# Router product turned round into column groups, masks of the first two batches shared by three engines, shared expert last in the last batch

## The diff under test

- Router: the weights, padded to 32 columns and in whole fp32, are now what is loaded into TensorE, and 128 tokens at a time stream through; the four blocks of 128 tokens fill four groups of 32 PSUM partitions. A batch needs 8 matmuls where the whole normalised activation is at hand (`landed`, as it came back from DRAM), and 16 in the batches that were turned by TensorE (high and low part). VectorE brings logits to the tokens by its transpose in blocks of 32x32, and the finished weights back in the same way; `weights_turn` and ScalarE's copy of it are gone. The store of the weights is four DMAs. `spread`, which overwrites `landed`, also waits for the router.
- Batches 0 and 1: the odd masks are a plain copy by ScalarE and a multiplication in place by GpSimd; the `at` remainders (`at_lo`) of those batches go to GpSimd. The first `x` is loaded in two halves, and the lows of most weight pieces go to GpSimd.
- Last batch: slot i takes the weights of expert i+1, the shared expert is slot 8; VectorE takes two of its `weigh` and two of its `split`.
- All tables of order and of PSUM banks are new; the start has 35 filler transposes in place of 79.

```diff
-    for s in range(SUBS):
-        ss = slice(s * P, (s + 1) * P)
-        dst = bk[:, s * 2 * E:(s + 1) * 2 * E]
...
-            nc.tensor.matmul(dst, XT[0][:, kc, ss],
-                             wr_parts[:, kc, :, :].rearrange("p t e -> p (t e)"),
-                             start=(s == 0 and kc == 0), stop=False, skip_group_check=True)
-            last = nc.tensor.matmul(dst[:, 0:E], XT[1][:, kc, ss], wr_parts[:, kc, 0, :],
-                                    start=False, stop=(kc == KC - 1), skip_group_check=True)
+    whole = [t.bitcast(f32) for t in (XT[0][:, :, :], XT[1][:, :, :])] if b in TURNED[1] else [None]
+    for n, src in enumerate(whole):
+        for kc in range(KC):
+            for s in range(SUBS):
+                rhs = landed[1][:, s, kc, :] if src is None else src[:, kc, s * P:(s + 1) * P]
+                last = nc.tensor.matmul(bk[RG * s:RG * s + RG, 0:P], wr[:, kc, :], rhs,
+                                        start=(n == 0 and kc == 0),
+                                        stop=(n == len(whole) - 1 and kc == KC - 1),
+                                        skip_group_check=True)
...
 elif name == "router":
-    nc.vector.tensor_reduce(
-        logit[:, :, :].rearrange("p s e -> p (s e)"),
-        bank[BANK["router", 0]][:, 0:SUBS * 2 * E].rearrange("p (s t e) -> p s e t", s=SUBS, t=2),
-        AX.X, ALU.add).then_inc(drained[BANK["router", 0]], 1)
+    nc.vector.transpose(logit[:, :, :].rearrange("p s e -> p (s e)"), bank[BANK["router", 0]][:, 0:P])\
+        .then_inc(drained[BANK["router", 0]], 1)
...
+    nc.vector.transpose(cw_t[:, :], cw[:, :, :].rearrange("p s e -> p (s e)")).then_inc(cw_turned, 1)
...
-elif name == "weights_turn":
-    pe.wait_ge(cw_ready, CW_READY["rank1", 0, b])
-    nc.tensor.transpose(bk[0:E * SUBS, 0:P], cw[:, :, :].rearrange("p e s -> p (e s)"), ident)\
-        .then_inc(filled, 1)
...
 elif name == "spread":
...
+    elif b > 0:
         wait_normal(dve, 1, b - 1)
+        wait_filled(dve, "router", 0, b - 1)
...
+elif name == "mask":          # ScalarE, then GpSimd; PE's values waits for `masked` as well
...
+    nc.scalar.activation(scores[:, i % SM, :, :].rearrange("p h q -> p (h q)"),
+                         bank[BANK["scores", i]][:, :], ACT.Copy)\
+        .then_inc(drained[BANK["scores", i]], 1)
...
+    nc.gpsimd.tensor_tensor(scores[:, i % SM, :, :], scores[:, i % SM, :, :],
+                            causal.unsqueeze(1).broadcast_to([P, 4, P]), ALU.mult).then_inc(masked, 1)
...
+def slot_weights(i, b):
+    return (i + 1) % SLOTS if b == B - 1 else i
```

## What the kernel has to compute

```python
q, k = elu(x @ Wq.T) + 1, elu(x @ Wk.T) + 1          # v = x @ Wv.T
num_i = q_i . sum_{j<=i} k_j v_j^T ;  den_i = q_i . sum_{j<=i} k_j
x = x + (num / den) @ Wo.T
scores = sigmoid(ln(x) @ gate_w.T)                    # (N, 8)
# two best of four groups by (scores + bias), then the 4 best experts in them
cw = 2.5 * chosen / sum(chosen)                       # (N, 8), 0 where not chosen
out = x + sum_e cw[:, e] * (silu(x @ Wg[e]) * (x @ Wu[e])) @ Wd[e] + shared(x)
```

## The kernel as it stood

| | |
|---|---|
| measured time | 1064.8 us |
| the profiled execution's own time | 1064.54 us |
| its span | 1062.7 us |
| TensorE (PE) busy | 1035.6 us, 97% |
| VectorE (DVE) busy | 857.4 us, 81% |
| GpSimd (POOL) busy | 515.6 us, 49% |
| ScalarE (ACT) busy | 421.1 us, 40% |
| one `mask` on VectorE, 128x512, mean of 256 | 679 ns |
| one `split` remainder on GpSimd, 128x512, mean of 144 | 1287 ns |
| one copy of 128x512 on ScalarE, mean of 144 | 627 ns |

### Its profile

The page is one execution under the profiler, slowest core; times in us unless marked ns, Lnnn a source line. Parts: engine busy times, 40 slices in busy tenths (PEclk is TensorE's granted clock), DMA queues, the critical chain, the costliest instruction groups (busy, mean ns, idle before and its releaser), DMA issues.

```text
span 1062.7 us, 22269 instructions
## 1 busy us (share of the span) xinstructions
PE 1035.6 (97%) x8481; PEld 878.6 (83%) x8481; DVE 857.4 (81%) x1856; ACT 421.1 (40%) x751; POOL 515.6 (49%) x423
## 2 busy tenths in 40 slices
PE   7899999999999999999999999999999999999998
PEld 6777888888788888878888887888878888888887
DVE  5999978798787979878798897879978798786553
ACT  5544342443435244352443434334342443431222
POOL 4223435535355463544635355463544645353556
PEclk9999999999999999999999999999999999999999
DMA  6001424444252453324434252453425444240512
GB/s 222 2 21 52 99 57 124 81 110 100 56 135 61 110 119 91 100 54 136 82 110 101 56 134 60 110 120 84 106 50 141 81 110 101 56 113 24 135 40 85
DMA packets 234889, 96.46 MB, mean 91 GB/s; under 512 B 161440, under 2 KB 217248, under 8 KB 234784
## 3 DMA queue, kind: packets, MB, share of 16 engines
q1 hardware_dynamic: 234784, 95.04, 35.5%
HBM read 66.57 MB, written 28.44 MB: 89 GB/s over the span
## 4 chain that ended last, share of the span: by engine, by line
PE 48%; DVE 9%; DMA 6%; issue 5%; POOL 4%; ACT 3%; SPq 1%; DVEq 0%; ACTq 0%; POOLq 0%
PE bank L918 30%; PE y_bank L918 11%; PE bank L1025 3%; DMA x_dram<-blocks 2%; PE bank L1039 2%; POOL h_lo L683 2%; DMA expo<-x_dram 2%; POOL et L679 1%; DVE stats L698 1%; ACT h_hi L637 1%; SPq L496 1%; DVE blocks L778 1%; PE bank L1012 1%; DMA cw_all<-cw_dram 1%; DVE et L895 1%
## 5 line engine op out<-in xcount | busy, mean ns | idle before, releaser
L683 POOL TENSOR_TENSOR h_lo<-et,h_hi 128x512 fp32r<-128x512 f32 x144 | 183.2, 1287 | 169.6 <-ACT h_hi L637 169.2
L918 PE MATMUL bank<-xt_hi,wg_hi 128*128 128x512 f32 x576 | 234.6, 407 | 0.5 <-DVE scores L805 0.3
L918 PE MATMUL bank<-xt_hi,wg_lo 128*128 128x512 f32 x576 | 228.9, 397 | 0.0
L918 PE MATMUL bank<-xt_lo,wg_hi 128*128 128x512 f32 x576 | 227.4, 395 | 0.0
L679 POOL TENSOR_TENSOR et<-et,cw_all 128x512 f32<-128x512 f32 x128 | 164.5, 1292 | 99.5 <-DVE et L901 66.1
L805 DVE TENSOR_TENSOR scores<-bank,cst 128x512 f32<-128x512 f32 x256 | 163.9, 679 | 25.4 <-PE bank L1025 20.5
L637 ACT ACTIVATE h_hi<-et 128x512 fp32r<-128x512 f32 x144 | 88.6, 627 | 212.7 <-POOL et L679 184.8
L918 PE MATMUL y_bank<-wd_hi,h_hi 128*128 128x256 f32 x576 | 164.8, 286 | 0.1
L895 DVE SCALAR_TENSOR_TENSOR et<-et,bank 128x512 f32<-128x512 f32 x144 | 97.0, 682 | 81.1 <-ACT et L628 79.7
L918 PE MATMUL y_bank<-wd_lo,h_hi 128*128 128x256 f32 x576 | 161.1, 280 | 0.0
L918 PE MATMUL y_bank<-wd_hi,h_lo 128*128 128x256 f32 x576 | 161.0, 280 | 0.0
(11 more groups left out here) (130 smaller groups left out, 1918.2 us busy)
## 6 DMA issues: line engine op xcount, KB each, us to landing
cw_all<-cw_dram SPq DMA_DIRECT2D x128, 256.0 KB, 3.7
x_dram<-blocks SPq DMA_DIRECT2D x112, 128.0 KB, 3.3
x_in<-in_x SPq DMA_DIRECT2D x16, 512.0 KB, 5.2
out_y<-x_mid SPq DMA_DIRECT2D x32, 256.0 KB, 3.8
num_t<-x_dram SPq DMA_DIRECT2D x15, 512.0 KB, 4.0
expo<-x_dram SPq DMA_DIRECT2D x13, 512.0 KB, 4.1
k_dram<-blocks SPq DMA_DIRECT2D x52, 96.0 KB, 2.7
k_tok<-k_dram SPq DMA_DIRECT2D x13, 384.0 KB, 3.4
```

Of the source, the lines that this page charges most:

```text
L683: nc.gpsimd.tensor_tensor(h_lo[:, i % HR, :], et[:, i % ET, :], h_hi[:, i % HR, :].bitcast(f32), ALU.subtract).then_inc(h_lo_done, 1)
L918: ins = nc.tensor.matmul(dst, l, r, start=first and n == 0, stop=last and n == 2, skip_group_check=shared)
```

## On the chip

The edit saved 2.9% of the run time.

The changed kernel took 1035.1 us (median of 4 runs, 1034.55 to 1036.0) against 1066.0 us beside it: ratio 0.9711, 95% interval 0.9692 to 0.973, about 31 us less. The prediction said 1035 us.

What follows compares the result with a forecast made beforehand. The prediction took TensorE to bound the equal steps and the end, and VectorE to be nearly full at the start. It summed 1064.8 - 24 - 6 = 1035 us, 8 times in 10 between 1027 and 1045.

Steps and rivals of the forecast that it cites:

- The router's block: Router in each batch: 16 short matmuls taking 1.78 us become eight taking 0.24 us, and a 0.11 us transpose goes.
- the dearer form with a high and a low part: Router in three turned batches: 16 matmuls of the new form taking 0.47 us, saving 1.3 us.
- as TensorE has no slack, all of this comes off the time: Router's TensorE saving in all batches shows fully in the time: about 13 x 1.65 + 3 x 1.4 = 26 us.
- The start: Opening batches: 16 masks of 679 ns, 11 us, leave the nearly full VectorE; estimated gain 6 us.
- The end: Last batch: the chain is almost wholly TensorE's products, so the order of the experts brings 0 to 1 us.
- Steps: Equal steps: router saving of 13 x 1.65 us, with 2 us in all taken back for waits.
- batches at the end: Router's share beyond the 13 batches: three batches at 3 x 1.4 us, within the 26 us.

## Looking back

### Why the prediction was right on the time and wrong on the way

- **The router's block became short, as forecast.** The forecast took 1.78 us to 0.24 us from matmuls of the same form; it measured 0.46 us, since an fp32 matmul stands as two records in the trace and the forecast counted eight where there are 16. (It also gave three batches the dearer form with a high and a low part, and there is one.) With the transpose of the weights (0.11 us) that is 1.43 us off TensorE per step, and the 13 steps show 1.41.
- **The step that failed: "as TensorE has no slack, all of this comes off the time".** It made the router's saving do the whole work of the equal steps and put the new order of their instructions at nothing. With the new router alone, in the old order, the kernel took 1060.2 us beside 1064.8 us: 4.6 us of 22 showed. The equal steps stayed at 63.95 us (63.85 before), and TensorE's idle time in 11 of them rose from 6.9 to 16.0 us; in the traces the 3.1 us between the spans lie behind batch 13's router.
- **Main cause of the measured 31 us: the cheaper router and the new order of the lists together.** An equal step took 63.85 us before, 63.95 us with the new router in the old order, 62.99 us with the new order and the router's matmuls issued four times over (1.77 us a block, like the old ones), and 61.83 us with both. The whole kernel took 1064.8, 1060.2, 1053.1 and 1035.1 us. Under the new order TensorE's work shows in the time (20.2 us of busy time more, 18.0 us longer), and the rest of the change is worth some 12 us with a dear router. In the 13 steps TensorE's busy time fell by 18.3 us and its idle time from 9.1 to 2.6 us.
- **What held the old order is known only in part.** The trace of before has a second chain, as long as a step and in large part off TensorE: k's trip through DRAM, expert weights queued behind it in SyncE's list, weighing on GpSimd, some products, x's trip, ScalarE's gate behind x's copy, the ranking, q and k. But it was not all. In the old order with the new router, the k and q products moved later gave 1057.4 us. With one weight load put ahead of k's trip as well, and q's second half earlier on VectorE, no transfer was left in the chain between 110 and 910 us, and the kernel still took 1056.8 us: TensorE's waits turned up at other instructions, for banks that VectorE takes late.
- **The order alone can take the gain away.** With nothing but two weight loads put behind k's trip to DRAM the changed kernel took 1107.5 us. This is not the old order put back, as that had only one of the two there. Which entries of the new order are needed stays open; I found no small set that brings the old order there.
- **The start was mis-sized, and the reason was half right.** The forecast gave 6 us for 16 masks taken off VectorE. Batch 2's router came 2.7 us earlier, the router's own saving in it. With those masks back on VectorE the changed kernel took 1046.7 us, 11.5 us more, so they do weigh on that start; some 4.5 of the 11.5 us may be TensorE's clock, which fell to 0.91 and 0.76 in two stretches of 20 us (an estimate, from busy time by missing clock). With the masks split in the old order the kernel took 8 us more than without (1065.4 against 1057.4 us). So the split is worth what its order makes of it. In the new start, with 44 filler transposes fewer, TensorE idles 17.8 of 104.6 us (13.7 of 106.8 before).
- **The end was right.** It was forecast that the order of the experts brings 0 to 1 us. The shared expert back in front gave 1033.7 us, ratio 0.9708 beside 0.9711: no difference. From batch 13's router to the end the changed kernel gained 4.0 us, and the router alone 3.1 us of it.
- **So the errors cancelled, which was luck.** Steps were forecast at 19.5 us (13 x 1.65, less 2) and gave 24.8; the start at 6 us and gave 2.2; batches at the end at some 3 us and gave 1.9.
- **What the profile of before had to say.** TensorE was 97% busy, and its share of the chain that ended last was 48%; in the changed kernel 87%. The Trainium skill (Perfetto Trace Analysis, "Identifying the Most-Contended Engine") says to optimise first the engine with the highest occupancy, though TensorE's headroom is to be judged by other figures than its busy time. Here the busiest was TensorE, and work taken from it alone bought 4.6 us of 22. Under "Optimization Strategy" the same page says to follow the gaps of that engine to what releases them. Done for one wait at a time in the old order, this bought 3.4 us more (1060.2 to 1056.8 us); the 22 us from there to 1035.1 us came only with the new lists as a whole, the masks among them. The share of the chain was no measure of the gain either: over the same runs it rose from 48% to 59, 75 and 79%, for 8 us in all.

### What to carry to other kernels

An engine that is 97% busy can still share its step with a second chain of the same length: before counting a saving on it one to one, look at its share in the chain that ended last, and follow that chain through one period. A low share is a warning; it doesn't say that cutting the chain pays. In a kernel scheduled by in-order lists, a cheaper block and the order go together; measure the block alone in the old order, and at its old cost in the new one. A load that others wait for should not stand in a queue behind a transfer that itself waits: two such loads cost the changed kernel 72 us.

### What was not expected of the hardware

- The granted clock. In the run whose TensorE waited 3.5 us in each step, the 4 us behind a wait ran at 0.50 (the 1.2 GHz level), the next at 0.90, then 1.00. Waits of 1.9 us (new router in the old order) and 2.1 us (one step of the run with two weight loads behind k's trip) left it at 1.00; one of 2.8 us in that run stood beside a stretch of 4 us at a mean of 0.68. Between 107 and 930 us the two slowest kernels had means of 0.95 and 0.97. So an order that leaves such a wait costs more than the wait: 59 us lie between the run with q's half ahead of the ranking's end and the one with it two entries later (1115.6 and 1056.8 us), and the waits listed for TensorE differ by 29 us (41.7 and 13.1).
- TensorE's busy time isn't its work: in the old order the same 11 steps with the new router are 687.4 us busy, in the new order 679.4 us. Part of it is that a matmul streaming 512 columns stands for 0.39 us where the next starts 0.23 us behind it, so the first 0.16 us of a wait behind it count as busy; the rest wasn't traced.
- TensorE's waits in the steps that vanished at one place came back at others with most of their sum, as the old order was changed: 17.0 us, then 12.2 + 3.1 us, then 8.7 + 4.4 us.
